# Second attention of a four-chunk transformer block: masked keys, and queries spread by DMA into zeroed blocks

### What is the reference?

```python
def _L0_attn_ref(x, w_q, w_k, w_v, w_o):          # second attention: 32 heads of width 16
    q, k, v = (proj(w_q), proj(w_k), proj(w_v))   # each to [B, 32 heads, S, 16]
    scores = jnp.einsum('bhqd,bhkd->bhqk', q, k) / jnp.sqrt(jnp.float32(D_K))
    attn = jax.nn.softmax(scores, axis=-1)
    out = jnp.einsum('bhqk,bhkd->bhqd', attn, v)
    out = out.transpose(0, 2, 1, 3).reshape(B, S, HIDDEN)
    return jnp.einsum('bse,oe->bso', out, w_o)

x = x + _L0_attn_ref(_L0_cond_ref(x, ...), w_q, w_k, w_v, w_o)   # _L0_cond_ref: attention with rope and LoRA
x = x + _L0_ffn_ref(_L0_cond2_ref(x, ...), ...)                   # two routed LoRA layers
```

### What was edited?

Now two key tiles are made, one with the rows of the odd heads zeroed and one with those of the even heads zeroed (two ACT copies with a scale column, two DVE operations for the rests). One arrangement of the queries serves both groups: `q_hi[:, h, :]` is zero outside band h and holds the queries inside it. GpSimd zeroes `q_hi` and `q_lo` once in each chunk, after the last scores of the first attention, ahead of its next weight split; after that eight DMAs of the SP queue (32 partitions x 512 fp32 each) copy the bands of each head block, behind the three weight loads of that block. The masked copies of the queries on ACT, DVE and POOL are gone. The scratch space for dynamic DMA is set to 4096, which makes room for the second key tile.

```diff
-        k_hi, k_lo = sb("k_hi", [P, CT], F32R), sb("k_lo", [P, CT], F32R)
+        k2_hi, k2_lo = sb("k2_hi", [P, 2, CT], F32R), sb("k2_lo", [P, 2, CT], F32R)
+        k_hi, k_lo = k2_hi[:, 0, :], k2_lo[:, 0, :]
...
@@ sync
+                def past(what, count):
+                    sp.wait_ge(what, count)
+                    sp.sem_inc(sp_past, 1)
+
+                def spread(hb):
+                    past(q2_hi_ok, c * KC + hb + 1)
+                    past(q_zero, c + 1)
+                    sp.wait_ge(s_full, soft(c, hb * 2 + 8))
+                    for h in range(GROUP):
+                        rows = slice(T * h, T * h + T)
+                        sp.dma_start(f(q_hi[rows, h, :]), q2_hi[rows, :]).then_inc(q_there, 16)
+                    b, n = ring_use(c, "b", 0, hb)
+                    sp.wait_ge(ring_free[b], n + 1 + PRIMED)
+                    for h in range(GROUP):
+                        rows = slice(T * h, T * h + T)
+                        sp.dma_start(f(q_lo[rows, h, :]), q2_lo[rows, :]).then_inc(q_there, 16)
                 with sp.Fori(0, KC) as hb:
                     for s in range(3):
                         load(c, "b", s, s, hb + QKV2_FIRST + 1, hb)
+                    spread(hb)
@@ tensor, scores2
-                    pe.wait_ge(qx_ok, (quad + 1) * 3)
+                    pe.wait_ge(q_there, (c * KC + hb + 1) * 2 * GROUP * 16)
...
-                    scores_and(k_hi, k_lo, None)
+                    scores_and(k2_hi[:, q, :], k2_lo[:, q, :], None)
@@ scalar
-                def spread(q, heads=range(GROUP)):
-                    for h in heads:
-                        col = C_HM + GROUP * q + h
-                        last = copy(q_hi[:, h, :], q2_hi, cst[:, col:col + 1])
...
                 def take_k(hb):
-                    copy(k_hi[:, :], full(use)[:, :]).then_inc(k2_hi_ok, 1)
+                    src = full(use)[:, :]
+                    copy(k2_hi[:, 0, :], src, cst[:, C_EVEN:C_EVEN + 1])
+                    copy(k2_hi[:, 1, :], src, cst[:, C_ODD:C_ODD + 1]).then_inc(k2_hi_ok, 1)
...
                     if not last:
-                        act.wait_ge(qx_ok, (quad + 2) * 3)
+                        act.wait_ge(q_there, (c * KC + hb + 1) * 2 * GROUP * 16)
                         take_q(hb + 1)
...
-                        spread_first(hb + 1, range(2))
                     exponent(group + 1, HD2 ** -0.5)
-                    if not last:
-                        spread(0, range(2, GROUP))
...
                         scores_out(group + 2)
-                        spread(1)
                         exponent(group + 2, HD2 ** -0.5)
@@ vector
-                def spread_lo(q):
-                    for h in range(1):
-                        last = ts(q_lo[:, h, :], q2_lo, cst[:, col:col + 1], None, ALU.mult)
...
-                    tt(k_lo[:, :], ring[b][:, :], f(k_hi[:, :]), ALU.subtract).then_inc(ring_free[b], 1)
+                    for q, col in enumerate((C_EVEN, C_ODD)):
+                        last = stt(out=k2_lo[:, q, :], in0=ring[b][:, :], scalar=cst[:, col:col + 1],
+                                   in1=f(k2_hi[:, q, :]), op0=ALU.mult, op1=ALU.subtract)
+                    last.then_inc(ring_free[b], 1)
...
                         take_scores(group + 2, True)
-                        spread_lo(1)
                         softmax_first(group + 2, False)
@@ gpsimd
+                pool.wait_ge(s_full, soft(c, KVH))
+                pool.sem_inc(pool_past, 1)
+                nc.gpsimd.memset(f(q_hi[:, :, :]), 0.0)
+                nc.gpsimd.memset(f(q_lo[:, :, :]), 0.0).then_inc(q_zero, 1)
                 split_epi(0)
                 hidden(c, 3, 0)
...
-                def spread_lo(hb, q):
-                    for h in (1, 2, 3):
-                        last = nc.gpsimd.tensor_tensor(q_lo[:, h, :], q2_lo, cst[:, col:col + 1].to_broadcast([P, CT]),
-                                                       ALU.mult)
...
-                        spread_lo(hb + 1, 0)
                         split_b(0, hb + 1)
                         split_b(1, hb + 1)
...
                         split_b(2, hb + 1)
-                        spread_lo(hb + 1, 1)
@@ kernel
-    nc = bacc.Bacc("TRN2", target_bir_lowering=False, num_devices=1)
+    nc = bacc.Bacc("TRN2", target_bir_lowering=False, num_devices=1, dynamic_dma_scratch_size=4096)
```

More of the change, by code:

```diff
@@ L259, in build @@
         p_hi_ok, p_ok, pv_full, o_hi_ok, o_ok = (sem(n) for n in ("p_hi_ok", "p_ok", "pv_full", "o_hi_ok", "o_ok"))
-        q2_hi_ok, k2_hi_ok, qx_ok = (sem(n) for n in ("q2_hi_ok", "k2_hi_ok", "qx_ok"))
+        q2_hi_ok, k2_hi_ok = (sem(n) for n in ("q2_hi_ok", "k2_hi_ok"))
+        q_zero, q_there, sp_past, pool_past = (sem(n) for n in ("q_zero", "q_there", "sp_past", "pool_past"))
         pv2_full, o2_sum, o2_ok, o2_hi_ok, o2_lo_ok = (sem(n) for n in ("pv2_full", "o2_sum", "o2_ok", "o2_hi_ok", "o2_lo_ok"))
@@ L732, in _ @@
                     split(c, "epi", 1 + j, EPI_ORDER[1 + j], None)
-                def spread(q, heads=range(GROUP)):
-                    for h in heads:
-                        col = C_HM + GROUP * q + h
-                        last = copy(q_hi[:, h, :], q2_hi, cst[:, col:col + 1])
-                    if h == GROUP - 1:
-                        last.then_inc(qx_ok, 1)
                 def split_b(s, hb):
@@ L750, in take_k @@
                     use = ring_use(c, "b", 1, hb)
-                    copy(k_hi[:, :], full(use)[:, :]).then_inc(k2_hi_ok, 1)
-                def spread_first(hb, heads):
-                    act.wait_ge(q2_hi_ok, c * KC + hb + 1)
-                    spread(0, heads)
+                    src = full(use)[:, :]
+                    copy(k2_hi[:, 0, :], src, cst[:, C_EVEN:C_EVEN + 1])
+                    copy(k2_hi[:, 1, :], src, cst[:, C_ODD:C_ODD + 1]).then_inc(k2_hi_ok, 1)
                 def take_v(hb):
@@ L770, in head_block @@
                 def head_block(hb, last=False):
-                    quad = (c * KC + hb) * 2
                     group = soft(c, hb * 2 + 8)
@@ L801, in _ @@
                 take_q(0)
-                spread_first(0, range(GROUP))
                 take_k(0)
@@ L1095, in head_block @@
                         take_k(hb + 1)
-                        spread_first(hb + 1)
                     dve.wait_ge(p_ok, group * 4 + 4)
@@ L1113, in _ @@
                 take_q(0)
-                spread_first(0)
                 take_k(0)
                 take_scores(soft(c, 8))
-                spread_lo(1)
                 softmax_first(soft(c, 8), False)
@@ L1280, in split_b @@
                     split(c, "b", s, s, hb + QKV2_FIRST + 1, hb)
-                def spread_lo(hb, q):
-                    b, n = ring_use(c, "b", 0, hb)
-                    pool.wait_ge(ring_free[b], n + 1 + PRIMED)
-                    pool.wait_ge(s_full, soft(c, 8 + hb * 2 + q))
-                    for h in (1, 2, 3):
-                        col = C_HM + GROUP * q + h
-                        last = nc.gpsimd.tensor_tensor(q_lo[:, h, :], q2_lo, cst[:, col:col + 1].to_broadcast([P, CT]),
-                                                       ALU.mult)
-                    last.then_inc(qx_ok, 1)
                 def head_block(hb, last=False):
@@ L1309, in head_block @@
                         pool.wait_ge(o2_lo_ok, c * KC + hb + 1 + PRIMED)
-                spread_lo(0, 0)
                 for s in range(3):
                     split_b(s, 0)
-                spread_lo(0, 1)
                 with pool.Fori(0, KC - 1) as hb:
```

### What does the profiler show before the change?

How to read it: one execution, slowest core, us unless ns; L and a number is a source line. 1 busy time by engine, 2 the same in 40 slices (tenths; PEclk the granted TensorE clock), 3 DMA queues, 4 the chain that set the end, 5 groups by cost and what they waited for, 6 DMA issues and landing times.

```text
span 2263.8 us, 29294 instructions
## 1 busy us (share of the span) xinstructions
PE 1963.8 (87%) x8224; PEld 1560.0 (69%) x8224; DVE 1634.7 (72%) x2209; ACT 1040.4 (46%) x1692; POOL 1356.9 (60%) x933
## 2 busy tenths in 40 slices
PE   6899998887889999887888999987788899998877
PEld 5677776665667777665666777765566777776655
DVE  7777676785687777578578767748757777775874
ACT  3444344773344344476334434447533433444752
POOL 6666565763556656576356656666535665666654
PEclk9999999999999999999999999999999999999989
DMA  4322222112323223210232322321023222322103
GB/s 141 88 81 87 87 70 86 53 35 65 114 75 94 89 72 92 71 57 24 75 114 81 88 87 69 98 76 41 23 78 117 88 87 75 88 86 82 35 18 105
DMA packets 76545, 175.07 MB, mean 77 GB/s; under 512 B 9904, under 2 KB 10032, under 8 KB 75440
## 3 DMA queue, kind: packets, MB, share of 16 engines
q1 hardware_dynamic: 76464, 174.09, 25.7%
HBM read 169.86 MB, written 4.19 MB: 77 GB/s over the span
## 4 chain that ended last, share of the span: by engine, by line
DVE 41%; PE 22%; issue 17%; POOL 11%; ACT 6%; DVEq 1%; ACTq 1%; POOLq 0%; DMA 0%; SPq 0%
POOL w_lo L1203 7%; DVE r_cos L980 5%; PE att L350 5%; PE att L352 4%; PE att L351 4%; DVE r_sin L977 4%; DVE r_sin L976 4%; DVE p_lo L893 4%; DVE r_cos L975 4%; PE ring L350 3%; PE ring L351 3%; DVE sc L884 3%; PE ring L352 3%; DVE sc L862 2%; DVE y_acc L993 2%
## 5 line engine op out<-in xcount | busy, mean ns | idle before, releaser
L1203 POOL TENSOR_TENSOR w_lo<-raw,w_hi 128x640 fp32r<-128x640 f32 x479 | 764.5, 1596 | 407.5 <-ACT w_hi L599 323.6
L350 PE MATMUL ring<-act_hi,w_hi 128*128 128x512 f32 x1072 | 430.3, 401 | 70.6 <-DVE y_acc L993 49.7
L599 ACT ACTIVATE w_hi<-raw 128x640 fp32r<-128x640 f32 x479 | 341.5, 732 | 257.3 <-DMA raw<-in_stream 213.5
L351 PE MATMUL ring<-act_hi,w_lo 128*128 128x512 f32 x1072 | 421.2, 393 | 0.0
L352 PE MATMUL ring<-act_lo,w_hi 128*128 128x512 f32 x1072 | 420.5, 392 | 0.0
L350 PE MATMUL ring<-o_hi,w_hi 128*128 128x512 f32 x704 | 280.8, 399 | 32.1 <-DVE o_lo L1111 15.0
L350 PEld LDWEIGHTS ring<-act_hi,w_hi 128*128 128x128 f32 x1072 | 203.8, 190 | 141.4 <-issue 63.9
L352 PE MATMUL ring<-o_lo,w_hi 128*128 128x512 f32 x704 | 276.1, 392 | 0.0
L351 PE MATMUL ring<-o_hi,w_lo 128*128 128x512 f32 x704 | 276.0, 392 | 0.0
L1203 POOL TENSOR_TENSOR p_lo<-pT,p_hi 32x512 fp32r<-32x512 f32 x128 | 189.2, 1478 | 129.5 <-ACT p_hi L599 123.4
L862 DVE STREAM_TRANSPOSE sc<-att 32x512 f32<-32x512 f32 x128 | 92.0, 719 | 203.0 <-PE att L352 200.4
(11 more groups left out here) (142 smaller groups left out, 3624.9 us busy)
## 6 DMA issues: line engine op xcount, KB each, us to landing
raw<-in_stream SPq DMA_DIRECT2D x481, 320.0 KB, 2.9
x_res<-in_xT SPq DMA_DIRECT2D x4, 1024.0 KB, 7.4
out_T<-y_acc SPq DMA_DIRECT2D x4, 1024.0 KB, 5.9
r_cos<-in_xT SPq DMA_DIRECT2D x10, 256.0 KB, 4.0
r_sin<-in_xT SPq DMA_DIRECT2D x10, 256.0 KB, 4.8
sc<-in_idx SPq DMA_DIRECT2D x5, 256.0 KB, 5.6
pT<-in_pos SPq DMA_DIRECT2D x5, 256.0 KB, 2.8
cst<-in_consts SPq DMA_DIRECT2D x1, 94.5 KB, 1.9
```

Of the source, the lines that this page charges most:

```text
L350: nc.tensor.matmul(out, w[0], x[0], start=start, stop=False)
L351: nc.tensor.matmul(out, w[1], x[0], start=False, stop=False)
L599: return nc.scalar.activation(out, in_, ACT.Copy, scale=scale)
L1203: return nc.gpsimd.tensor_tensor(out, whole, f(hi), ALU.subtract)
```

### What were the times without the change?

| | |
|---|---|
| time, median of 3 runs | 2269.23 us (2266.8 to 2270.69) |
| span of the profiled execution | 2263.8 us |
| PE busy (matmul) | 1963.8 us, 87% |
| DVE busy | 1634.7 us, 72% |
| POOL busy | 1356.9 us, 60% |
| ACT busy | 1040.4 us, 46% |
| chain that ended last, by engine | DVE 41%, PE 22%, issue 17%, POOL 11%, ACT 6% |
| DMA queue q1 | 25.7% of 16 engines' span |
| stretch 396 to 510 us (second attention, first chunk) | PE 93.54, DVE 91.60, ACT 82.37, POOL 79.98 us busy of 114.00; PE clock 0.94 |

### What was predicted before the run?

The prediction took a chain from scores on PE through softmax on DVE and ACT to the values as the bound. 2.8 + 3.8 - 0.4 - 0.5 - 1.0, say 5 us a chunk, gave 2249 us, between 2230 and 2267.

### Did it help?

The kernel now needs 0.85% more time.

| | before | after |
|---|---|---|
| time, median of 4 runs | 2269.87 us | 2289.51 us |
| ratio (95% interval) | | 1.0085 (1.0071 to 1.0099) |
| span of the profiled execution | 2263.8 us | 2289.6 us |
| busy: PE / DVE / ACT / POOL | 1963.8 / 1634.7 / 1040.4 / 1356.9 us | 1977.7 / 1603.5 / 970.8 / 1259.4 us |
| one chunk in the trace (from one routing stage to the next) | 559.7 us | 566.5 us |

The kernel became slower by 19.6 us, 4.9 us a chunk, though three engines have less to do. By its span the profiled execution of before was about 4 us faster than its median, and that of after took 2291.5 us, 2 us more than its median; so the traces differ by 25.8 us where the times differ by 19.6.

A forecast was written before the change was run, and what follows sets the result against it.

The forecast's parts named there:

- a gain of 20 us: Whole kernel: about 5 us less in each chunk of the second attention, 20 us in four chunks.
- The first DMAs of a chunk would cost about 1 us: First spread, in SP's queue behind a load whose buffer POOL frees late: may hold up the chunk's first scores about 1 us.
- 3.8 us a chunk from DVE's copy ahead of the softmax: Next three head blocks: without DVE's masked copy ahead of the softmax the transpose starts 1.26 us earlier, 3.8 us in all.
- 2.8 us a chunk from the odd scores' wait for POOL: First odd scores, once a chunk: PE's 2.79 us wait for POOL's three masked copies goes, about 2.8 us gained.
- A second key operation on DVE, 0.4 us lost: On DVE a second key operation of about 0.69 us replaces a 0.55 us copy, losing some 0.4 us a chunk.
- Zeroing up to 0.5 us: POOL's added zeroing of the queries, against 6.6 us of idle time there: counted as 0.5 us lost a chunk.
- the bound of 9.3 us: POOL's zeroing of 4096 columns, at the pace of its masked copies, takes at most 9.3 us.
- The prediction's way to a slower time: Zeroing spills 2.7 us, first DMAs land 5 us late, softmax gain is lost: 5 us more a chunk, 2289 us; chance 0.14.

### Why it became slower where a gain of 20 us was forecast

The main cause: in each chunk the first scores of the second attention now wait for DMAs where engines used to write the queries in time. PE idled 4.81 us for the last of eight DMAs that copy the queries into their bands, and its 12 matmuls, which then ran mostly at the half clock, took 5.12 us in place of 3.06: 6.9 us a chunk. With the first block's queries written by ACT and DVE, and all else as changed, the kernel took 2268.5 us instead of 2289.5; before the change it took 2269.9. Taking the DMAs of the first block away gives the whole loss back. The gain that was to outweigh a loss did not come either, as the second point tells.

Point by point, by the steps of the prediction:

- **The first DMAs of a chunk would cost about 1 us: this step failed, they cost 6.9.** The prediction saw that these DMAs stand in SP's queue behind a load whose buffer comes free late. It had no duration for eight DMAs one after another. SP needed 0.59 us to issue one and landing took 2.0 us more, so the last queries were there 6.5 us after the first issue. With these DMAs ahead of the loads in the queue the wait fell from 4.81 to 2.04 us and the time to 2275.1 us; so the order is one part, issuing and landing the other. The Trainium skill ("DMA: Bandwidth & Descriptors", section "Issuing engines are not separate DMA queues") calls the time to initiate a DMA usually small relative to the DMA itself. For one DMA here it was 0.59 us against 2.0 us; but eight initiations follow each other, 5.1 us in all, while their landings overlap, and PE needs the last. And the prediction left the clock out: after the wait the late scores took another 2.06 us in each chunk; with the queries written by engines they began after a wait of 0.96 us and ran at the full clock.
- **3.8 us a chunk from DVE's copy ahead of the softmax: this step failed too, in its size and in its path.** The 1.26 us by which the copy held up the transpose were read in the second head block and counted three times; in the third and fourth block the same copy held it up by 0.40 us. And the copy was read as standing on the chain since DVE was at it when the transpose could have begun. But the next thing that the chain needs there are the values on PE, which go into the same PSUM tile as the scores and ended only 0.4 us before DVE used them. When the copy alone was moved behind the first half of the softmax in the kernel before, the time from the read of the scores to the use of the values fell from 4.93 to 4.60 us in the second block, 0.33 for 1.26, and stayed at 4.58 in the fourth; the kernel gained 4.4 us rather than 15. In the changed kernel this time is 6.17 us in all three blocks, as it had been in one of them before: the values start after up to 3.63 us of idle time and run at 0.43 us a matmul rather than 0.23. With 12 spare matmuls put into that gap it was 4.58, 4.58 and 5.02 us, and the kernel took 2279.8 us.
- **2.8 us a chunk from the odd scores' wait for POOL: the wait is gone, the gain was 2.2.** The first odd scores are read 8.22 us after the even ones instead of 10.40. PE's idle time of 2.79 us was not the measure: DVE had waited 1.23 us for these scores, and that went. The other 0.95 came from DVE's own work up to that read, with its copy gone and the subtraction of the softmax at 0.69 us, where it had taken 1.19 while POOL made its copies. Now the scores are ready 2.3 us before DVE comes to read them.
- **A second key operation on DVE, 0.4 us lost: about right, and small.** The two take 1.41 us where a key operation and a query copy took 0.69 and 0.55.
- **Zeroing up to 0.5 us: it cost nothing.** Both memsets took 3.6 us and left 3.17 us of idle time ahead of the next weight split; the bound of 9.3 us, from POOL's masked copies, was far too high.

The sum in the first chunk's trace: +6.9 for the first scores, -2.2 for the second, +0.7 for the loop of head blocks (82.71 against 82.00 us), against the forecast +1.0, -2.8 and -3.4. The prediction's way to a slower time named late first DMAs and a lost softmax gain, and both came; that its 2289 us is the measured time is luck, since it had 2.7 us for the zeroing, which cost nothing, and 5 for the DMAs, which cost 6.9.

Another 1.4 us of the 6.8 us by which a chunk grew in the traces lie behind the last scores, and here the clock differed too. The second router's stretch, from DVE's copy of its logits to the sum in `y_acc`, took 15.1 to 15.2 us before at a granted clock of 1.00 and 16.7 after at 0.90, in all four chunks. It took 16.7 us as well when only DVE's copy was moved in the kernel before, and 15.1 in three chunks of four with the first queries written by engines. What sets it isn't shown; so some of what a trace of one execution gains or loses in a chunk isn't the edit's own work.

### What carries over to other kernels?

Before a producer on an engine is replaced by DMAs, find the first consumer in each round, not the typical one: the later head blocks here never waited for their DMAs, but in the first PE was free for the scores 4.8 us after the first queries were there, the first issue came 3 us after them, and eight issues and a landing take 6.5. Count the issues of one queue one after another, and look at what stands in front of them. Before a row is multiplied by the number of blocks, read the same row in the other blocks: the copy that cost 1.26 us in one cost 0.40 in two. Work that stands ahead of the next step on one engine is worth only the distance to what else that step waits for: read the end of every input of the step, not only the idle or busy time before it.

### What did the runs show of the hardware?

- An issue of a 64 KB SBUF to SBUF DMA took 0.59 us of SP's time in the median of q_hi's 64, and 1.9 to 2.6 us passed to landing. A POOL memset of 128x2048 fp32 took 1.80 us, 0.45 us for 512 columns, where POOL's masked copy of 512 columns took 1.04 in the median.
- DVE's masked copy of the queries took 1.33 us where it ran beside POOL's copies (from 434.6 to 437.8 us), and 0.47 us when it was moved behind them; in two other blocks it took 0.48 and 0.49, and the subtraction after it, now the one beside POOL's copies, 1.11 in place of 0.69. That POOL is the cause was not tested by itself.
- PE's matmuls fell to 0.43 us from start to start, the half level, after it had idled 4.81 us (granted clock 0.56 in the stretch), after 3.63 us, and after 2.04 us (0.64); after 0.96 us they ran at the full clock. The Trainium skill ("TensorE: Matmul & The Clock Gate", section "HAM oscillation — how this bites in real kernels") describes a loop whose waits for data make each next group of matmuls start at the low clock; the first scores here agree, with a granted clock of 0.56 after the wait for DMA in each of the four chunks. Which stretch falls was not settled by the gap ahead of it alone. In the changed kernel the values at 453 us began after 1.77 us of idle time and their stretch kept a clock of 1.00; with spare matmuls in an earlier gap the same values began after 1.78 us, and their stretch fell to 0.90:

```profile
453.13 0.49 PE L362 MATMUL att<-p_hi,v_hi 128*128 128x512 f32 x1 [1.77 <-DVE p_lo L888]
...
448.80:464.50 15.70, 11.77 (x52) 8.88 (x50) 13.56 (x18) 11.84 (x20) 9.39 (x6) 1.00 0.28 75
```

```profile
452.81 0.49 PE L362 MATMUL att<-p_hi,v_hi 128*128 128x512 f32 x1 [1.78 <-DVE p_lo L894]
...
456.38 0.63 PE L363 MATMUL att<-p_hi,v_lo 128*128 128x512 f32 x1
```

The first fence is the changed kernel (a row of PE's timeline, then its stretch), the second PE's timeline with the spare matmuls; its row of 0.63 us is one of these values at the half clock.
